# Attention 2 of a four-layer cross-attention kernel: the order of the score products, the keys and the turning of the maxima within a batch

## The chip, the cores and the metric

The kernel runs on one core of a Trainium2 chip. The metric is the device time in microseconds (us) of one execution. Each engine of the core (TensorE or PE for matmuls, VectorE or DVE, ScalarE or ACT, GpSimd or POOL, SyncE or SP for the transfers) works through its own instructions in program order; semaphores order the engines among each other.

## The reference, cut to what matters

Four layers follow one another on x (16 batches of 100 rows, width 256) with a context of 16 batches of 361 rows. The first layer has a causal self attention ("attention 1"), a cross attention ("attention 2") and a feed-forward part. The change touches the cross attention alone:

```python
q = x @ ca_q_W.T + ca_q_b
k = encoder_output @ ca_k_W.T + ca_k_b
v = encoder_output @ ca_v_W.T + ca_v_b
ca = _mha(q, k, v, c_Wq, c_bq, ..., causal=False)   # 16 heads of 16
x = _ln(x + ca, ln2_g, ln2_b)
```

Within `_mha` the scores of a head are `q k^T / 16`, a softmax over the 361 keys follows, and the result is multiplied by the values.

## The kernel before, in words

The kernel is built stage by stage; attention 2 is the stage `c0`. Each engine has a function that walks over the 16 batches of a stage and, in each batch, over one string of tokens, `ORDER["c0"]` (line 146). The string is the hand-written order: every engine picks out the tokens that concern it and issues its part of each, so the string sets the order of PE, DVE and ACT at once. POOL and SP have orders of their own.

What the tokens of `c0` do in batch b:

- **T0 to T7** are score products that serve only to find the maxima of the softmax, for the next batch b + 1 (`pe_tops`, line 511; matmul line 532). One T is a pair: two matmuls of 32 rows by 100 columns against 361 keys, in bf16, on two of the four 32-row strips of the array, into the two PSUM banks of one "double bank". T0 and T1 together use all four strips. On DVE the same token is one reduction of the pair to its row maxima (`dve_maxima`, line 1551; line 1571), which also gives the double bank free.
- **X** turns the finished maxima by a transpose on PE (`pe_turn`, line 558; line 563). It waits for the maximum of T7. On DVE, X spreads the result to the rows that the scores need (`dve_rows`, line 1573; line 1582).
- **R0 to R5** are the rounds of the real scores of batch b, in float32 (`pe_scores`, line 565; lines 589 and 593): first the maxima are subtracted by a matmul with ones, then the products are added. PE issues two rounds at each even token, into two double banks. On ACT each round is one exponential over both banks (`act_probs`, line 1195; line 1210), which gives them free. It is called "the exponential of R0" and so on below.
- **P1** and **p0** are the products of the probabilities with the values, second half of batch b - 1 and first half of batch b (`pe_values`, line 598; line 633). After P1, ACT copies the second heads out in two steps (`act_second`, line 1183; lines 1192 and 1193), and on DVE **n0** forms the sums and the reciprocal and **n1** the normalised result (`dve_normalise`, line 1587; lines 1603 to 1616).
- **V0 to V2** are the values of batch b + 1 (`pe_vals`, line 500; line 447), **K0** and **K1** the keys of batch b + 2 (`pe_keys`, line 489; line 497), both into one double bank that ACT empties in two copies for each half (`act_keys`, line 1155; lines 1160 and 1164).
- **F** is a slot for work of another kind ("fill": `pe_fill`, line 783; `dve_fill`, `act_fill`). A group is four batches and has 12 slots. Slots 0 and 1 hold the two output products w0 and w1 of the group before (`pe_out`, line 637), slot 3 a mean and slot 6 a variance of its normalisation; from slot `PRE_AT` on (3 before) stand the two query products q0 and q1 of the next group (not in the last group). The slots left hold nothing on PE.

So four kinds of batch follow one another: with w0 and w1 (batches 0, 4, 8, 12), with the mean and the queries (1, 5, 9; 13 has the mean alone), with the variance (2, 6, 10, 14), and without fill (3, 7, 11, 15). Batch 15 has no T, X, V or K, batch 14 no K. The variance of batch 2 and the w0, w1 and mean before it belong to attention 1.

T, R and K all take their double banks from one ring of three, in turn, in PE's order:

```python
lin = {"s0": Ring([4, 5, 6]), "c0": Ring([6, 7]), ...}
wide = {"s0": Ring([0, 2], 2), "c0": Ring([0, 2, 4], 2), ...}
```

`Ring.take` (line 338) makes PE wait until whoever reads the bank's content before has finished: DVE's maximum for a T, ACT's exponential for an R, ACT's copies for K. PE takes the banks of both rounds of an R token before it issues the first. So every T, R or K waits for the third double bank back. P0, V, X and the fill take single banks from a second ring of two.

In the order of before, R0 and R1 take the banks of T0 and T1; T3 takes that of R1, T4 that of R2, R4 and R5 those of R3 and T3, T5 that of T4, T6 that of R4, T7 that of R5, and K that of T5. In the order of after, R0 and R1 take the banks of the keys of the batch before and of T0, R2 and R3 those of T1 and R0, T2 that of R1, T3 that of R2, R4 and R5 those of R3 and T2, T4 that of T3, T5 that of R4, T6 that of R5, T7 that of T4, and K that of T5.

Of the kernel before, what the change touches and what calls it, by code (L numbers as in the profile page):

```python
# [118 lines left out]
for a in ATT.values():  # L119
# [23 lines left out]

ORDER = {
# [5 lines left out]
}  # L150
POST_AT = {"s0": 3, "c0": 0, "s1": 2, "c1": 0, "c2": 6}
PRE_AT = {"s0": 11, "c0": 3, "s1": 4, "c1": 3, "c2": 1}
NORM_OF = {"s0": "n1", "c0": "n2"}
AFTER = {"f0": "c0", "f1": "s1", "f2": "c1"}
FINAL = ("c2", B - 1)
# [44 lines left out]
def build(nc, book, x_in, ctx_in, vec_in, const_in, src_in, w0_in, w1_in, w2_in, tw_in, out, spill):  # L200
    known = book.known
    with ExitStack() as ctx:
# [461 lines left out]
        def together(*parts):  # L664

            for _ in itertools.zip_longest(*parts):
                yield
# [5 lines left out]
        def later(slots, part):  # L673
            for _ in range(slots):
                yield
            yield from part
# [59 lines left out]
        def pe_pre(pe, t, g):  # L736
            for which in ("q", "k") if ATT[t]["self"] else ("q",):
                for m in range(DC):
                    if t == "c2":
                        yield from pe_query(pe, t, g, m, which)  # L740
                    else:
                        for _ in pe_query(pe, t, g, m, which):
                            pass
                        yield
# [38 lines left out]
        def pe_fill(pe, t, g):  # L783
# [10 lines left out]
            if g + 1 < NG:  # L794
                parts.append(later(PRE_AT[t], pe_pre(pe, t, g + 1)))
            return together(*parts)
# [484 lines left out]
        def act_pre(act, t, g):  # L1281
            for which in ("q", "k") if ATT[t]["self"] else ("q",):
                for m in range(DC):
                    if t == "c2":
                        yield
                    act_query(act, t, g, m, which)
                    yield
# [26 lines left out]
        def act_fill(act, t, g):  # L1314
# [11 lines left out]
            if g + 1 < NG:  # L1326
                parts.append(later(PRE_AT[t], act_pre(act, t, g + 1)))
            return together(*parts)
# [1028 lines left out]
```

## Time and profile before

| what | value |
|---|---|
| median of 3 runs | 1533.06 us (1532.91 to 1533.58) |
| the profiled execution's own time | 1533.99 us |
| its span, first to last instruction | 1532.3 us |
| PE busy | 1459.3 us, 95% of the span |
| DVE busy | 759.5 us, 50% |
| ACT busy | 651.7 us, 43% |
| mean granted clock of PE | 0.991 of full speed |
| attention 2, batch 0 to the last R token of batch 15 | about 181 to 420 us of the span |

The times of the trace are microseconds from the start of the span. Matmuls are pipelined, so the end of one and the start of the next overlap a little; the text therefore takes the distance from start to start where it can.

### The profile page before, as it was taken

Reading aid. Unit: us, or ns where it says so; the run is one execution under the profiler, and the core shown is the slowest. Engines: PE = TensorE matmul, PEld = TensorE weight load, DVE = VectorE, ACT = ScalarE, POOL = GpSimd, SP = SyncE. Lnnn points to the kernel's source line nnn. Section 1 sums busy time; section 2 is a strip of 40 time slices with the busy share of each in tenths; the row PEclk is TensorE's granted clock in tenths of the full one; section 3 lists DMA queues with packets and bytes.
Section 4 is the critical chain, followed back from the end, with each engine's and each line's share of the span. In section 5 each row is a group of like instructions: output and inputs, shape, how many; then the busy total and the mean of one; then the engine's idle time right before and its main releaser. Section 6 shows DMA issues by size and latency. Waiting matters only on the chain.

```text
span 1532.3 us, 28708 instructions
## 1 busy us (share of the span) xinstructions
PE 1459.3 (95%) x12202; PEld 939.0 (61%) x12202; DVE 759.5 (50%) x1591; ACT 651.7 (43%) x1394; POOL 261.4 (17%) x443
## 2 busy tenths in 40 slices
PE   9999899999899999999999999999899999989998
PEld 8665556565555566555677765554566667655576
DVE  1576767777633365211233332323777777852132
ACT  2665555656643432111334432224555454443244
POOL 1443200101000010000112210000245544500000
PEclk9999999999999999999999999999999999999999
DMA  4321000000000100000200000000000000020032
GB/s 164 106 61 40 11 29 2 2 2 1 2 28 1 62 22 1 21 0 0 83 1 1 1 1 28 0 1 7 28 2 2 2 2 2 2 81 0 0 99 62
DMA packets 19562, 36.85 MB, mean 24 GB/s; under 512 B 2058, under 2 KB 17386, under 8 KB 18282
## 3 DMA queue, kind: packets, MB, share of 16 engines
q1 hardware_dynamic: 19434, 35.01, 6.9%
q8 instruction: 96, 1.57, 0.4%
q14 instruction: 32, 0.26, 0.1%
HBM read 33.36 MB, written 1.64 MB: 23 GB/s over the span
## 4 chain that ended last, share of the span: by engine, by line
PE 87%; DVE 6%; ACT 5%; issue 1%; DVEq 0%; ACTq 0%
PE psum L447 40%; PE psum L863 11%; PE psum L497 8%; PE psum L593 6%; PE psum L633 6%; DVE maxima L1571 3%; PE psum L589 3%; ACT probs L1210 3%; PE psum L532 2%; PE psum L968 2%; PE psum L996 1%; PE psum L977 1%; PE psum L1009 1%; PE psum L549 1%; PE psum L563 1%
## 5 line engine op out<-in xcount | busy, mean ns | idle before, releaser
L1571 DVE TENSOR_REDUCE maxima<-psum 100x2 f32<-100x722 f32 (+3 forms) x332 | 245.9, 760 | 144.4 <-PE psum L532 119.1
L447 PE MATMUL psum<-x_resid,weights 128*128 128x400 f32 x832 | 295.8, 506 | 3.0 <-ACT probs L1210 1.7
L447 PEld LDWEIGHTS psum<-x_resid,weights 128*128 128x128 f32 x832 | 157.4, 192 | 119.6 <-issue 5.8
L1210 ACT ACTIVATE probs<-psum 128x800 f32<-128x800 f32 (+3 forms) x224 | 168.0, 787 | 100.0 <-PE psum L593 99.8
L863 PE MATMUL psum<-weights 128*128 128x400 f32 x512 | 174.8, 499 | 0.7 <-DVE maxima L1571 0.7
L447 PE MATMUL psum<-weights,ctx_t 128*128 128x256 f32 (+1 forms) x576 | 157.4, 397 | 3.1 <-ACT ctx_t L1132 2.4
L863 PEld LDWEIGHTS psum<-weights 128*128 128x128 f32 x512 | 97.2, 190 | 75.1 <-DVE maxima L1571 0.8
L497 PE MATMUL psum<-ctx_t,weights 128*128 128x361 f32 x384 | 135.3, 478 | 1.6 <-DVE weights L1846 0.8
L447 PEld LDWEIGHTS psum<-weights,ctx_t 128*128 128x128 f32 (+1 forms) x576 | 99.8, 186 | 44.1 <-issue 10.7
L1132 ACT ACTIVATE weights<-psum 128x400 f32<-128x400 f32 (+2 forms) x80 | 37.9, 475 | 205.5 <-PE psum L447 205.4
L633 PE MATMUL psum<-probs,values 128*32 128x100 f32 (+5 forms) x3328 | 113.4, 255 | 0.9 <-DVE q_then_o L1629 0.3
L1181 ACT ACTIVATE values<-psum 128x256 f32<-128x256 f32 (+2 forms) x176 | 67.7, 385 | 109.2 <-PE psum L447 74.2
L2075 POOL TENSOR_TENSOR q_masked_bf<-q_then_o,ones 128x200 bf16<-128x200 f32 x48 | 25.2, 528 | 502.0 <-ACT q_then_o L1132 431.8
L1846 DVE TENSOR_TENSOR weights<-psum,weights 128x400 f32<-128x400 f32 x64 | 36.8, 574 | 134.9 <-PE psum L447 118.6
L633 PEld LDWEIGHTS psum<-probs,values 128*32 128x32 f32 (+5 forms) x3328 | 86.4, 115 | 24.3 <-issue 16.3
L593 PE MATMUL psum<-q_masked,keys 32*128 32x200 f32 (+4 forms) x1408 | 96.3, 332 | 0.0
L497 PEld LDWEIGHTS psum<-ctx_t,weights 128*128 128x128 f32 x384 | 68.9, 193 | 34.4 <-issue 6.1
L1132 ACT ACTIVATE weights<-psum,vectors 128x400 f32<-128x400 f32 x80 | 45.9, 592 | 96.1 <-PE psum L447 95.0
L593 PEld LDWEIGHTS psum<-q_masked,keys 32*128 32x128 f32 (+4 forms) x1408 | 79.2, 179 | 0.0
L2109 POOL TENSOR_TENSOR staged<-probs 128x400 f32<-128x400 f32 x46 | 47.4, 1030 | 145.6 <-ACT probs L1210 145.6
L532 PE MATMUL psum<-keys_bf,q_masked_bf 32*100 32x361 bf16 (+1 forms) x448 | 66.3, 348 | 3.8 <-ACT probs L1132 1.6
L1642 DVE TENSOR_TENSOR x_resid<-psum,x_resid 128x400 f32<-128x400 f32 x32 | 18.4, 575 | 103.7 <-PE psum L863 78.3
(168 smaller groups left out, 2076.0 us busy)
## 6 DMA issues: line engine op xcount, KB each, us to landing
weights<-in_w SPq DMA_DIRECT2D x2, 3072.0 KB, 9.6
staged<-in_ctx SPq DMA_DIRECT2D x32, 128.0 KB, 2.2
values<-in_ctx SPq DMA_DIRECT2D x32, 128.0 KB, 2.2
weights<-in_w SPq DMA_DIRECT2D x3, 1024.0 KB, 4.8
weights<-in_src SPq DMA_DIRECT2D x1, 2368.0 KB, 14.0
weights<-in_w SPq DMA_DIRECT2D x1, 2048.0 KB, 7.9
weights<-in_tw SPq DMA_DIRECT2D x2, 1024.0 KB, 5.1
staged<-in_ctx SPq DMA_DIRECT2D x16, 105.0 KB, 2.2
```

Of the source, the lines that this page charges most:

```text
L447: i = nc.tensor.matmul(PS[0:rows, bk, 0:n], lhs, rhs, start=k == 0, stop=k == len(terms) - 1)
L497: i = nc.tensor.matmul(PS[:, bk + m, 0:C], w(WN[t][1], c, m * P, (m + 1) * P), CT[:, b, c, :], start=c == 0, stop=c == DC - 1)
L532: i = nc.tensor.matmul(PS[0:S, bk + d, 0:C], queries_bf(t, b, i0 + d, c, e), keys_bf(t, b, i0 + d, c, e), start=True, stop=True)
L589: nc.tensor.matmul(PS[0:kn, bk, 0:len(of) * n], ONEB[rows, 0:kn], maxima.unsqueeze(2).broadcast_to([a["tile"], c1 - c0, chunks, n]), start ...
L593: i = nc.tensor.matmul(PS[0:kn, bk, m * n:(m + 1) * n], keys_of(t, b, i0 + d, c, a["keys"][kc][0], kn), queries_of(t, b, i0 + d, c), start ...
L633: mm = nc.tensor.matmul(PS[head_rows(t, i, e), bk, o:o + S], lhs, probs_of(t, b, i, c, kc, kn, e), start=kc == 0, stop=kc == lastk)
L863: i = nc.tensor.matmul(PS[:, bk, 0:N], w(wd, k, m * P, (m + 1) * P), hidden[:, k, :], start=k == 0, stop=k == 7)
L1132: nc.scalar.activation(out, PS[0:rows, bank(use), 0:n], func, **kw).then_inc(act_results, mark("act", point or f"{use} out"))
L1181: nc.scalar.activation(dst, src, ACT.Copy).then_inc(act_results, mark("act", f"{use} out"))
L1210: nc.scalar.activation(PT[0:kn, k % PROBS_KEPT, :, 0:n], PS[0:kn, bk:bk + 2, 0:n], ACT.Exp).then_inc(act_results, mark("act", f"{t} p{b} { ...
L1571: nc.vector.reduce_max(top, src, AX).then_inc(dve_results, mark("dve", f"{t} m{b} {j}"))
L2109: nc.gpsimd.tensor_tensor(to[:, :, c0:c1, :], parts[:, :, :, 0, :], parts[:, :, :, 1, :], ALU.add).then_inc(pool_results, mark("pool", f"{ ...
```

## The change

The string of tokens of `c0` is replaced, and the slot from which the queries stand goes from 3 to 2. Nothing else changes: the same instructions are issued, in another order. A batch opens with T0 and T1 where it opened with T0, T1 and T2; T2, T3 and T4 each stand alone among the other work, one place after where T3, T4 and T5 stood; T5 and T6 follow the first slot, T7 the second; V2 follows the third slot; X follows K1 where it stood between K0 and K1; n0 comes before T2 on DVE, n1 after T3; the three slots stand after T4, T6 and T7 where they stood after T5, T7 and p0.

```diff
 ORDER = {
...
-    "c0": "T0 T1 T2 P1 n0 n1 R0 R1 V0 R2 T3 R3 V1 T4 R4 R5 T5 F V2 T6 T7 F K0 X K1 p0 F",
+    "c0": "T0 T1 P1 n0 R0 R1 V0 R2 R3 T2 V1 T3 n1 R4 R5 T4 F T5 T6 F T7 F V2 K0 K1 X p0",
...
-PRE_AT = {"s0": 11, "c0": 3, "s1": 4, "c1": 3, "c2": 1}
+PRE_AT = {"s0": 11, "c0": 2, "s1": 4, "c1": 3, "c2": 1}
```

## Rows read from the trace of the kernel before

**Rows 1.** Waits of PE, 180 to 420 us: engine line, releaser: total, times, longest.

```profile
PE psum L589 <- DVE maxima L1571: 8.3, 14, 0.6
```

**Rows 2.** Timeline of PE, batch 7 (no fill): start, duration, line, operation, count, idle before.

```profile
291.38 0.51 PE L532 MATMUL psum<-keys_bf,q_masked_bf 32*100 32x361 bf16 x6
291.82 1.24 PE L633 MATMUL psum<-probs,values 128*32 128x100 f32 x48
293.65 0.35 PE L589 MATMUL psum<-max_rows,ones_bf 32*128 32x400 bf16 x4 [0.59 <-DVE maxima L1571]
...
294.61 1.13 PE L447 MATMUL psum<-weights,ctx_t 128*128 128x256 f32 x4
295.69 0.38 PE L589 MATMUL psum<-max_rows,ones_bf 32*105 32x400 bf16 x4
...
296.58 0.32 PE L532 MATMUL psum<-keys_bf,q_masked_bf 32*100 32x361 bf16 x2
296.83 1.13 PE L447 MATMUL psum<-weights,ctx_t 128*128 128x256 f32 x4
297.89 0.35 PE L532 MATMUL psum<-keys_bf,q_masked_bf 32*100 32x361 bf16 x2
298.40 0.35 PE L589 MATMUL psum<-max_rows,ones_bf 32*128 32x400 bf16 x4
...
299.54 1.11 PE L447 MATMUL psum<-weights,ctx_t 128*105 128x256 f32 x4
300.58 0.85 PE L532 MATMUL psum<-keys_bf,q_masked_bf 32*100 32x361 bf16 x4
...
304.24 1.25 PE L633 MATMUL psum<-probs,values 128*32 128x100 f32 x48
305.41 0.51 PE L532 MATMUL psum<-keys_bf,q_masked_bf 32*100 32x361 bf16 x6
```

**Rows 3.** Timeline of ACT, batch 7: second heads, then the exponentials by twos.

```profile
293.45 0.42 ACT L1193 ACTIVATE second_heads<-psum,constants 128x200 f32<-128x200 f32 x1
294.71 1.57 ACT L1210 ACTIVATE probs<-psum 128x800 f32<-128x800 f32 x2 [0.84 <-PE psum L593]
...
296.78 1.56 ACT L1210 ACTIVATE probs<-psum 105x800 f32<-105x800 f32 x2 [0.23 <-PE psum L593]
...
299.46 1.57 ACT L1210 ACTIVATE probs<-psum 128x800 f32<-128x800 f32 x2 [0.85 <-PE psum L593]
```

**Rows 4.** Timeline of DVE, batch 7: maxima of T0 to T2, start of n0, n1.

```profile
291.78 2.55 DVE L1571 TENSOR_REDUCE maxima<-psum 100x2 f32<-100x722 f32 x3 [1.65 <-PE psum L532]
294.24 0.42 DVE L1603 SCALAR_TENSOR_TENSOR second_heads<-psum,constants,second_heads 128x200 f32<-128x200 f32 x1
...
296.76 0.37 DVE L1616 TENSOR_TENSOR q_then_o<-second_heads,denoms 128x200 f32<-128x200 f32 x1
```

**Rows 5.** Timeline of PE, end of batch 4 (T6 T7, w1, K0) and start of batch 5.

```profile
254.27 0.36 PE L532 MATMUL psum<-keys_bf,q_masked_bf 32*100 32x361 bf16 x4
254.56 1.61 PE L447 MATMUL psum<-q_then_o,weights 128*128 128x400 f32 x4
256.01 1.38 PE L497 MATMUL psum<-ctx_t,weights 128*128 128x361 f32 x4
...
259.82 0.51 PE L532 MATMUL psum<-keys_bf,q_masked_bf 32*100 32x361 bf16 x6
```

**Rows 6.** Timeline of PE, batch 6 (variance): the variance, K0, X with its wait.

```profile
284.82 0.94 PE L447 MATMUL psum<-t,ones_mean 128*128 128x400 f32 x2
...
286.84 1.49 PE L497 MATMUL psum<-ctx_t,weights 128*128 128x361 f32 x4
288.73 0.30 PE L563 MATMUL psum<-constants,maxima 100*128 100x100 f32 x1 [0.41 <-DVE maxima L1571]
```

**Rows 7.** Timeline of PE, batch 14: X with its wait.

```profile
410.04 0.30 PE L563 MATMUL psum<-constants,maxima 100*128 100x100 f32 x1 [1.82 <-DVE maxima L1571]
```

**Rows 8.** Windows of 1 us, batch 15: length, engines' busy time, granted clock, DMA.

```profile
412.00:413.00 1.00, 1.00 (x32) 0.97 (x24) 0.00 (x0) 0.00 (x0) 0.00 (x0) 0.50 0.00 0
```

## The prediction, made before the changed kernel was run

> **What bounds the kernel now.** I began with the page's busy times, where PE is busy for almost the whole span, so time comes only from PE's idle spots or from its own work. The list of PE's waits between 180 and 420 us shows attention 2's largest: the first matmul of a round (line 589) waits for a maximum of DVE, 14 times, 8.3 us in total [rows 1], 0.59 us in each batch from 1 to 14. The timeline of PE in a batch without fill shows the place: T0, T1, T2, P1, the wait, R0 [rows 2]. R1 takes T1's bank, so R0 stands until T1's maximum is done: DVE starts the three maxima 0.40 us after PE starts T0 and needs 2.55 us for them [rows 2, 4], 0.82 from start to start and 0.91 for one; T1's ends 0.40 + 0.82 + 0.91 = 2.13 after T0's start, R0 starts at 2.27. In the batches with a variance X waits too [rows 6], and in batch 14 for longer [rows 7].
>
> **The clockwork, from the rows.** I count from PE's start of T0 (291.38). Before: P1 at 0.44, R0 at 2.27, V0 at 3.23, R2 at 4.31, T3 at 5.20, V1 at 5.45, T4 at 6.51, R4 at 7.02, V2 at 8.16 (after T5), T6 and T7 at 9.20, next T0 at 14.03 [rows 2]. ACT starts the exponential of R0 1.06 after R0; the first of a pair ends 0.84 after its start, the second 1.57 [rows 3]. The same holds for R2 (1.09) and R4 (1.06). So the exponentials of R1, R3 and R5 end 2.63 to 2.66 after their token's start. A waiting engine starts about 0.06 after the end it waits for: R3's exponential ends at 4.31 + 2.65 = 6.96, R4 starts at 7.02.
>
> **The change, step by step, in a batch without fill.** T0 and T1 cost 0.30, as two pairs in line do (254.27 to 254.56) [rows 5], in place of 0.44 for three. P1 takes 1.17 (304.24 to 305.41) [rows 2]. R0 now needs T0's maximum alone, done at 1.31, and the bank of the keys, which ACT empties while p0, T0, T1 and P1 run. It starts at 0.30 + 1.17 = 1.47, where it started at 2.27: **0.80 earlier**. V0 follows at 2.43, R2 at 3.51 (its banks: T1's maximum 2.13, R0's exponential 1.47 + 1.06 + 0.84 = 3.37), T2 at 4.40 (R1's exponential 4.10), V1 at 4.65, T3 at 5.71 (R2's exponential 5.44). R4 waits for R3's exponential, 3.51 + 2.65 + 0.06 = 6.22, as before.
>
> On DVE n0 now stands before T2's maximum, and behind n0 everything else of DVE queues. n0 waits for ACT's second heads, whose last ends 293.45 + 0.42, that is 2.05 after P1's start [rows 2, 3]: n0 starts at 0.30 + 2.05 + 0.06 = 2.41 and takes 2.52 (294.24 to 296.76) [rows 4]. T2's maximum runs from 4.93 to 5.84, in time for R5 (6.22). T3's runs from 6.11 to 7.02. T4 takes T3's bank: 7.02 + 0.06 = 7.08, and PE gets to it at 6.22 + 1.14 - 0.28 = 7.08 (R4 to V2 in rows 2 is two rounds and a lone pair, 1.14). This fits with nothing to spare. T4 ends at 7.36, where T5 ended at 8.16.
>
> From here the ring hits back. T5 takes R4's bank: 6.22 + 1.06 + 0.84 + 0.06 = 8.18, so PE stands 0.82. T6 takes R5's: 6.22 + 2.63 + 0.06 = 8.91, PE stands 0.48 after T5's 0.25. V2, which before lay between T5 and T6 and covered this, is now queued behind. T6 and T7 end at 9.21, V2 (1.04) at 10.25, and from K0 to the next T0 it is 3.81 where X does not wait (256.01 to 259.82) [rows 5]: 14.06 against 14.03. **Without fill the gain is 0** (-0.03).
>
> **With w0 and w1.** w0 takes 1.45 [rows 5] and covers T5's and T6's wait. The gain is the 0.80, less 0.28 for T7, which now stands alone between two pieces of fill (a lone T3 takes 0.25 to the next start [rows 2], a block of two pairs 0.30 [rows 5]), less 0.07 because w0 needs n1, which now follows T3's maximum (7.02 + 0.37 [rows 4] + 0.06 = 7.45 against 7.36): 0.45. q0 moves in here from the next batch, at equal cost.
> On the lone pair row and rule differ. A third pair in line costs 0.44 - 0.30 = 0.14 [rows 2, 5]; two pairs between 128-row work cost 0.30, both changes of tiling within it [rows 5].
> The Trainium skill, "TensorEngine Tiling (Array Packing)", Tiling Modes, says that a change of the tiling mode drains TensorE; it gives no time, and no row here shows a drain by itself. By that rule a lone pair pays what a block pays, by the row of three in line 0.14; four batches differ by 0.56 us in all.
> I keep 0.28, since T7's neighbours are 128-row work as that block's are, and 0.14 as the lower end.
>
> **With the mean and q1.** Over 2 us of fill stand after T4 (q1 is of w's shape, 1.45 [rows 5]; a mean's product lasts 0.94 [rows 6]) and cover both waits; T5, T6 and T7 in line cost 0.44 in place of 0.30: 0.80 - 0.14 = 0.66.
>
> **With the variance.** Before, X waited for T7's maximum; K0 to the next T0 took 291.38 - 286.84 = 4.54 [rows 2, 6], 0.73 over the 3.81. After, X stands behind K1, which ends at about 12.9 (K0 from 10.25, two halves of 1.38 [rows 5]). On DVE, T6's maximum ends at 10.31, then comes the normalisation's scaling, two operations on twice n1's elements, by estimate 1.1 us (at most four times n1's 0.37, 1.5), then T7's maximum, done by 12.7 at the latest: X no longer waits. Before: 8.16 + 2.02 (284.82 to 286.84) + 4.54 = 14.72; after: the variance ends at 8.30 [rows 6], T6 still starts at 8.91, and the batch ends at 14.06. Gain 0.66.
>
> **The ends of the stage.** Batch 13 (mean without queries): 0.66, less 0.12, because T5's maximum now queues behind the mean's subtraction (8.39 + 1.1 + 0.91 = 10.4) and K0 waits for it: 0.54. Batch 14 has no K to cover X: before, T6 and T7 started at 8.16 + 2.02 - 0.30 = 9.88 and X came 0.40 + 0.82 + 0.91 + 0.06 later, at 12.07; now the scaling stands before T7's maximum, 10.22 + 1.1 + 0.91 + 0.06 = 12.29. That is 0.22 lost. Batch 15 has neither T nor X: 0.
>
> **What else is moved.** No DMA is issued by a moved token. SP's weight loads wait for products of the stage's end and come a few us earlier, long before their use; POOL's masks wait for the queries and R5, which come no later. ACT runs the normalisation's last step ahead of V2's and the keys' copies in batches 2, 6 and 10; R0 needs the keys' bank 2.6 us after K1's end (12.9 to 14.06 + 1.47), so this is covered; without that cover each tenth of lateness would cost 0.3 us in all. X itself costs between nothing and its whole 0.30 [rows 6] more after K1 than between the keys, over 14 batches 0 to 4.2 us; I take 0.04 each, 0.5, since the 3.81 from K0 to T0 is already two keys of 1.38 and a p0 of 1.17 less 0.12 of overlap, that is, X's neighbours hide it, and p0 needs nothing that K1 did not have.
>
> **The sum.** 4 x 0.45 + 3 x 0.66 + 3 x 0.66 + 0.54 - 3 x 0.03 - 0.22 = 6.0 us, less 0.5 for X: 5.5 us. The profiled execution took 1533.99, which would become 1528.5; against the median of 1533.06 it is **1527.5 us**.
>
> **Rivals.**
> 1. *The gain is given back in the ring.* T4 fits with no margin. If DVE comes to T3 0.4 us later than I lay out (the second heads' copy on ACT is what n0 waits for), T4 comes late in every batch by that, 14 x 0.4 = 5.6 us, and nothing is left: 1533.0, within 0.2% (3.1 us, about what a measurement of this kernel can tell from no change). For it: DVE's new idle spot before n0. Against it: the copy's row gives n0's start as laid out, and DVE is idle for 1.65 us before T0's maximum [rows 4], so nothing of the batch before reaches into it.
> 2. *The clock falls.* In a batch without fill PE stands 0.82 and 0.48 us with one lone pair between; before, the 0.59 and the wait within T6 and T7 (0.85 for what takes 0.30) lay 7 us apart [rows 2, 5]. After X's wait of 1.82 us [rows 7] the granted clock went to 0.50, 1.2 GHz in place of 2.4 [rows 8], for over 3 us; each us at half speed loses half a us, so such a fall costs about 1.7. If it decides wherever T5 and T6 both wait, in batches 2, 3, 6, 7, 10, 11 and 13, it costs 7 x 1.7 = 11.9: 1533.1 - 5.5 + 11.9 = 1539.5, **slower**. It decides when two waits that sum to 1.3 us act on the clock as one of 1.82. Against it: each of the two waits is less than half of the 1.82 that stood before the fall.
> 3. *The first wait does not go.* If the keys' bank comes free no sooner than T1's maximum did, R0 stays at 2.27, and the single pairs cost 14 x 0.14 to 0.28: 1533 + 3 = 1536. Against it: by the same layout K1's copies have 2.6 us from K1's end to R0.
>
> **Chances.** The layout as forecast 0.72 (0.70 of it faster by over 0.2%, the rest within). Given back in the ring 0.16, within. The clock 0.08, of which 0.07 slower. The first wait stays 0.04, half of it slower. Faster 0.70, same 0.21, slower 0.09. The forecast's own ends are 1526.4 (T7 at 0.14, no cost of X) and 1531.3 (X at its whole 0.30); the clock's falls, one after batch 14's wait among them, may come or go with the times of the waits, 1.7 us each. The range reaches down past the first and up to the given-back case: 1523.5 to 1533.
>
> **What would show it.** Right: the 14 waits of line 589 for a maximum are gone; T5 and T6 in batches without fill show waits for exponentials (line 1210) of some 0.8 and 0.5; the 0.41 before X is gone except in batch 14; from T0 to T0 it is about 14.05 in batches 6 and 7 alike. Wrong: a wait for maxima before T4, a granted clock of 0.5 within attention 2, or an R0 that waits for the keys' copies.

## The result, and the profile after

The changed kernel took 1526.14 us in the median of 20 runs (1523.25 to 1535.63), the kernel before 1533.22 us in 20 runs beside it: a ratio of 0.9959, 95% interval 0.995 to 0.9967. That is 7.1 us, or 0.41%, faster. In a second session the ratio was 0.9963 (0.995 to 0.9977), 5.2 us. The profiled execution took 1528.51 us, 5.5 us less than that of before, with a span of 1526.8 us.

The page of the changed kernel: the chain that ended last, by engine, then two groups of instructions (busy and mean ns, then idle time before them and its releaser).

```profile
PE 88%; ACT 6%; DVE 5%; issue 1%; DMA 0%; SPq 0%; DVEq 0%; ACTq 0%
...
L1571 DVE TENSOR_REDUCE maxima<-psum 100x2 f32<-100x722 f32 (+3 forms) x332 | 245.7, 758 | 119.7 <-PE psum L532 95.8
...
L532 PE MATMUL psum<-keys_bf,q_masked_bf 32*100 32x361 bf16 (+1 forms) x448 | 67.7, 349 | 7.2 <-ACT probs L1210 4.7
```

PE is still the bound. DVE reduces as many maxima as before, and line 532, the score pairs, now waits for exponentials. Where those waits are, the list of PE's waits between 180 and 420 us says (engine line, releaser: total, times, longest):

```profile
PE psum L532 <- ACT probs L1210: 4.7, 10, 0.8
PE psum L589 <- ACT probs L1210: 4.3, 17, 1.0
PE psum L563 <- DVE maxima L1571: 1.9, 1, 1.9
```

The 14 waits of line 589 for a maximum, 8.3 us [rows 1], are gone from the list. The 10 new waits of line 532 are T5 and T6. X (line 563) waits once, in batch 14. Of the 17 waits of line 589, two (0.94 and 1.02) lie in batch 15; the other 15 are R4's, 0.16 each.

The timeline of PE shows it place by place: first the end of batch 6 (variance), then batch 7 (no fill), to its end.

```profile
282.35 0.94 PE L447 MATMUL psum<-t,ones_mean 128*128 128x400 f32 x2
283.21 0.36 PE L532 MATMUL psum<-keys_bf,q_masked_bf 32*100 32x361 bf16 x2
283.90 0.36 PE L532 MATMUL psum<-keys_bf,q_masked_bf 32*100 32x361 bf16 x4 [0.33 <-ACT probs L1210]
...
287.57 0.25 PE L563 MATMUL psum<-constants,maxima 100*128 100x100 f32 x1
...
288.92 0.36 PE L532 MATMUL psum<-keys_bf,q_masked_bf 32*100 32x361 bf16 x4
289.21 1.24 PE L633 MATMUL psum<-probs,values 128*32 128x100 f32 x48
290.39 0.35 PE L589 MATMUL psum<-max_rows,ones_bf 32*128 32x400 bf16 x4
...
295.14 0.35 PE L589 MATMUL psum<-max_rows,ones_bf 32*128 32x400 bf16 x4 [0.16 <-ACT probs L1210]
...
296.00 0.35 PE L532 MATMUL psum<-keys_bf,q_masked_bf 32*100 32x361 bf16 x2
297.10 0.35 PE L532 MATMUL psum<-keys_bf,q_masked_bf 32*100 32x361 bf16 x2 [0.75 <-ACT probs L1210]
297.83 0.36 PE L532 MATMUL psum<-keys_bf,q_masked_bf 32*100 32x361 bf16 x4 [0.37 <-ACT probs L1210]
298.12 1.11 PE L447 MATMUL psum<-weights,ctx_t 128*105 128x256 f32 x4
299.07 2.59 PE L497 MATMUL psum<-ctx_t,weights 128*128 128x361 f32 x8
301.50 0.25 PE L563 MATMUL psum<-constants,maxima 100*128 100x100 f32 x1
301.68 1.24 PE L633 MATMUL psum<-probs,values 128*32 128x100 f32 x48
302.86 0.36 PE L532 MATMUL psum<-keys_bf,q_masked_bf 32*100 32x361 bf16 x4
```

Against [rows 2]: P1 follows two pairs, R0 starts 1.47 after T0 where it started 2.27 after it, without a wait. The time comes back to PE at T5 (0.75) and T6 (0.37), where no fill stands. From T0 to T0 it is 13.94 here (14.03 before). In batch 6 it is 13.93 (14.72 before): X has lost its wait of 0.41 [rows 6], and of the two waits only T6's 0.33 is there, since the variance lies before T5.

Batch 14, answering to [rows 7]: the wait before X is there still, and the values behind it take 3.33 where batch 14 of before shows 3.05.

```profile
404.77 0.30 PE L563 MATMUL psum<-constants,maxima 100*128 100x100 f32 x1 [1.89 <-DVE maxima L1571]
405.09 3.33 PE L633 MATMUL psum<-probs,values 128*32 128x100 f32 x96
```

The windows of 1 us right after it show why (length, busy time of PE, its weight loads, DVE, ACT and POOL, then granted clock, DMA): half speed, as in [rows 8].

```profile
406.00:407.00 1.00, 1.00 (x36) 1.00 (x32) 0.00 (x0) 0.00 (x0) 0.00 (x0) 0.56 0.06 16
407.00:408.00 1.00, 1.00 (x32) 1.00 (x28) 0.00 (x0) 0.00 (x0) 0.00 (x0) 0.50 0.00 0
```

For all that follows, the distance from R0 of one batch to R0 of the next is the measure, taken from the trace of each kernel (rows in hundredths may give 0.01 more or less). It repeats to 0.01 us between the two profiled executions of the changed kernel (209.82 from batch 0 to batch 14 in both), so it tells apart what the times can't. Batch 14 itself, where the clock falls, is 14.31 in the one and 14.16 in the other. Batches 0 to 3, then 12 to 14:

| kernel | 0 | 1 | 2 | 3 | ... | 12 | 13 | 14 | 0 to 14 |
|---|---|---|---|---|---|---|---|---|---|
| before | 16.11 | 16.84 | 15.40 | 14.03 | | 16.11 | 14.73 | 13.02 | 216.65 |
| after | 17.17 | 14.83 | 14.37 | 13.94 | | 15.75 | 14.16 | 14.31 | 209.82 |

(Batch 0 now has q0, 1.45, that batch 1 had.) From T0 of batch 0 to R0 of batch 15 it is 232.13 before and 225.78 after: **6.35 us** less (6.50 by the second profile), which both measured differences, 7.1 and 5.2 us, hold within their intervals. The profiled execution shows 5.5, because its stage begins 1.44 us later and what follows it is 0.6 us shorter. In the profiles of the kernels below the stage begins anywhere from 180.2 to 182.5.

### The profile page after: what moved, and what is told of

Its sections match the earlier page's. It is cut to its first block, busy times and chain, and to the rows that moved or that the text cites. A ratio compares the mean times of both kernels' runs of the same rounds, so it can differ in the third digit from the quotient of the medians.

```text
span 1526.8 us, 28706 instructions
## 1 busy us (share of the span) xinstructions
PE 1458.5 (96%) x12202; PEld 940.4 (62%) x12202; DVE 757.5 (50%) x1591; ACT 652.2 (43%) x1394; POOL 261.4 (17%) x443
## 3 DMA queue, kind: packets, MB, share of 16 engines
HBM read 33.36 MB, written 1.64 MB: 23 GB/s over the span
## 4 chain that ended last, share of the span: by engine, by line
PE 88%; ACT 6%; DVE 5%; issue 1%; DMA 0%; SPq 0%; DVEq 0%; ACTq 0%
PE psum L447 40%; PE psum L863 11%; PE psum L497 8%; PE psum L633 7%; PE psum L593 6%; ACT probs L1210 3%; PE psum L589 3%; PE psum L532 2%; PE psum L968 2%; PE psum L996 1%; PE psum L977 1%; PE psum L1009 1%; DVE maxima L1571 1%; PE psum L549 1%; PE psum L627 1%
## 5 line engine op out<-in xcount | busy, mean ns | idle before, releaser
L1582 DVE TENSOR_TENSOR max_rows<-psum,constants 128x400 bf16<-128x400 f32 (+1 forms) x80 | 39.1, 488 | 68.9 <-PE psum L563 68.9
```

## The experiments

Theory: the short opening takes away R0's wait, X behind K1 takes away X's wait, and what is gained in batches without fill goes back to the ring at T5 and T6. The rivals are those of the prediction, and for each part that it does nothing.

**1. X alone.** The kernel before, X moved behind K1, nothing else.

```diff
-    "c0": "T0 T1 T2 P1 n0 n1 R0 R1 V0 R2 T3 R3 V1 T4 R4 R5 T5 F V2 T6 T7 F K0 X K1 p0 F",
+    "c0": "T0 T1 T2 P1 n0 n1 R0 R1 V0 R2 T3 R3 V1 T4 R4 R5 T5 F V2 T6 T7 F K0 K1 X p0 F",
```

> The kernel before with X put behind K1 and nothing else. My theory: X's waits go, so from K0 to the next T0 each batch takes 3.81 us: batches 2, 6, 10 and 13 gain 0.73 each, batches 3, 7 and 11 gain 0.23 each, 3.6 us in all; the 14 waits of R0 stay as they are. T0 of batch 0 to T0 of batch 14 becomes 213.2 us (216.84 before), the time about 1529.6. Rival A (the later turning comes back as a longer wait of R0, since DVE's rows come later too): no gain, 1533. Rival B (X costs its whole 0.30 behind K1): 4.2 lost against 3.6 won, 1533.8.

Measured: 1529.24 us, ratio 0.9977 (0.9968 to 0.9985) to the 1532.74 of before in that session, 3.5 us faster. The variance batches went from 14.72 to 14.08 (batch 2 from 15.40 to 14.75), batch 13 from 14.73 to 14.07, the batches without fill from 14.03 to 13.88; the others moved by 0.03 at most, and 0 to 14 is 213.39, 3.3 less where 3.6 was expected. Rivals A and B are out. Its waits of PE, same stretch:

```profile
PE psum L589 <- DVE maxima L1571: 8.3, 14, 0.6
...
PE psum L563 <- DVE maxima L1571: 1.8, 1, 1.8
```

So about half of the whole gain is X's move, and it does not touch R0's 14 waits. The 0.15 in batches without fill was a wait too. Batch 7 of before, the maxima of T6 and T7 on DVE, then K0 and X on PE:

```profile
300.98 1.73 DVE L1571 TENSOR_REDUCE maxima<-psum 100x2 f32<-100x722 f32 x2 [0.41 <-PE psum L532]
```

```profile
301.37 1.48 PE L497 MATMUL psum<-ctx_t,weights 128*128 128x361 f32 x4
302.76 0.30 PE L563 MATMUL psum<-constants,maxima 100*128 100x100 f32 x1
```

T7's maximum ends at 302.71 and X starts 0.05 behind it, 1.39 after K0, where it comes 1.21 after K0 in batch 4, in which it is not late. (Some 0.1 of the difference is K0's place behind a pair, see experiment 5.) The list of waits did not name it.

**2. X back between the keys.** The changed kernel with K0 X K1.

```diff
-    "c0": "T0 T1 P1 n0 R0 R1 V0 R2 R3 T2 V1 T3 n1 R4 R5 T4 F T5 T6 F T7 F V2 K0 K1 X p0",
+    "c0": "T0 T1 P1 n0 R0 R1 V0 R2 R3 T2 V1 T3 n1 R4 R5 T4 F T5 T6 F T7 F V2 K0 X K1 p0",
```

> The changed kernel with X put back between K0 and K1. My theory: X then waits for T7's maximum wherever other work of DVE stands before it: about 1.0 us in batch 2, 0.75 in batches 6 and 10, 0.55 in batch 13, 0.5 in batches 1, 5 and 9, nothing where there is no fill or w0 and w1: 4.5 us more than the changed kernel, about 1530.6. Rival A (only the four waits of before come back, 0.73 each): 2.9 more, 1529.0. Rival B (the place of X is worth nothing once the opening is short): 1526.1.

Measured: 1532.15 us, ratio 0.9994 (0.9985 to 1.0002): no difference from before can be told. Waits of PE, one row: X's are back.

```profile
PE psum L563 <- DVE maxima L1571: 4.5, 5, 1.9
```

Batches 6 and 10 lose 0.92, batches 1, 5 and 9 0.40 each, batch 13 0.39, batch 2 1.15; batches without fill 0.02 each. That is 4.7 us up to batch 14, as expected (4.5). In the new order T7's maximum is the late one, so X's place is worth more than in the old (4.7 against the 3.3 of experiment 1, 216.65 less 213.39). The 0.02 is the clean price of X's place where X waits for nothing.

This profile showed something besides. In batch 3, behind the same two waits as in any batch without fill, the clock fell. (Ahead of them, X of batch 2 had waited 1.12; X of batch 6, ahead of batch 7, waited 0.67.) Timeline of PE, then the windows:

```profile
238.84 0.35 PE L532 MATMUL psum<-keys_bf,q_masked_bf 32*100 32x361 bf16 x2 [0.75 <-ACT probs L1210]
239.57 0.48 PE L532 MATMUL psum<-keys_bf,q_masked_bf 32*100 32x361 bf16 x4 [0.37 <-ACT probs L1210]
239.98 2.04 PE L447 MATMUL psum<-weights,ctx_t 128*105 128x256 f32 x4
```

```profile
238.00:239.00 1.00, 0.25 (x4) 0.12 (x2) 0.87 (x1) 1.00 (x2) 0.94 (x2) 1.00 0.00 0
239.00:240.00 1.00, 0.63 (x7) 0.15 (x5) 0.81 (x2) 0.52 (x1) 0.72 (x1) 0.84 0.00 0
240.00:241.00 1.00, 1.00 (x7) 0.74 (x4) 1.00 (x3) 0.00 (x0) 0.00 (x0) 0.50 0.00 0
```

V2 takes 2.04 where it takes 1.11, and the batch 15.60 where batch 7 of this profile, with the same waits, takes 13.96: 1.64 us for one fall.

**3. The queries at slot 3.** The changed kernel, the queries one slot later, as before.

```diff
-PRE_AT = {"s0": 11, "c0": 2, "s1": 4, "c1": 3, "c2": 1}
+PRE_AT = {"s0": 11, "c0": 3, "s1": 4, "c1": 3, "c2": 1}
```

> The changed kernel with the queries from slot 3 again. My theory: q0 goes back to the batch with the mean, where T7 then stands alone behind q1; the same work, one more lone pair in three batches, 0.1 to 0.3 each: 0 to 0.9 us more, within what the runs can tell, about 1526.6. Rival (the queries are what covers the waits for exponentials): two batches' waits of 1.1 us would open in each group, 3 us more, 1529.

Measured: 1528.45 us, ratio 0.997 (0.9959 to 0.9981). Batches 0 and 1 together take 32.22 in place of 32.00, 4 and 5 32.18 in place of 31.94: 0.24 for each of three groups, 0.7 us, within the expected 0 to 0.9; the other batches stand as in the changed kernel, but for batch 11. That one took 15.62 in place of 13.93: another fall of the clock behind T5 and T6. The ratio is 0.0011 over that of the changed kernel, 1.7 us and so more than 0.7, but the intervals overlap. Three of its six runs show a mean clock of 0.990 and 1529.4 us or more, the others 0.992 to 0.993 and 1527.5 us or less. That the rest of the difference is such falls is argued from this; only one run has a trace.

**4. The opening alone.** The kernel before with the new opening, n0 and n1, the singles in their new places, the first slot behind T4, V2 ahead of T5; X stays between the keys, the queries at slot 3.

```diff
-    "c0": "T0 T1 T2 P1 n0 n1 R0 R1 V0 R2 T3 R3 V1 T4 R4 R5 T5 F V2 T6 T7 F K0 X K1 p0 F",
+    "c0": "T0 T1 P1 n0 R0 R1 V0 R2 R3 T2 V1 T3 n1 R4 R5 T4 F V2 T5 T6 T7 F K0 X K1 p0 F",
```

> The short opening alone: every T one place later, slots, V2 and X where they stood (V2 between T4 and T5). My theory: R0 starts 0.80 earlier in every batch, but K0 then waits for T5's maximum and X for T7's, since V2 now stands ahead of three pairs: nothing is won without fill and with the variance, about 0.5 in each batch with w0 and w1 or with the mean: 3 to 4 us faster than before, about 1529.6, with new waits of K0 (line 497) of about 0.5 and of X (line 563) of 0.4 or more. Rival (R0's wait is the gain, and where V2 and X stand does not matter): 14 x 0.66 = 9.2 faster, 1524.

Measured: 1527.93 us, ratio 0.9967 (0.9955 to 0.9978), 4.8 us faster; 0 to 14 is 212.24, 4.4 less, near the 3 to 4 expected and far from the rival's 9.2. Batches with w0 and w1, and those with mean and queries, gain 0.65 each (15.46, 16.18); variance (14.74) and no fill (14.05) gain nothing. Waits of PE:

```profile
PE psum L497 <- DVE maxima L1571: 4.9, 7, 0.9
...
PE psum L563 <- DVE maxima L1571: 3.1, 5, 2.5
```

The wait of R0 is gone, as in the change. Where V2 covers T5's and T6's waits, the time comes back one step later: K0 (line 497) waits for T5's maximum, because T5, T6 and T7 now stand in line behind V2. In the seven batches 2, 3, 6, 7, 10, 11 and 13 the gain goes back in this way. With V2 behind T7, as in the change, most of it goes back at T5 and T6: against X alone (experiment 1), batches without fill take 13.94 for 13.88, those with the variance 13.93 for 14.07.

**5 and 6. V2 behind T5, V2 ahead of T5**, both with X behind K1 and the queries at slot 3. They ask which of the two waits is the cheaper.

```diff
-    "c0": "T0 T1 P1 n0 R0 R1 V0 R2 R3 T2 V1 T3 n1 R4 R5 T4 F T5 T6 F T7 F V2 K0 K1 X p0",
+    "c0": "T0 T1 P1 n0 R0 R1 V0 R2 R3 T2 V1 T3 n1 R4 R5 T4 F T5 V2 T6 T7 F K0 K1 X p0 F",
...
-    "c0": "T0 T1 P1 n0 R0 R1 V0 R2 R3 T2 V1 T3 n1 R4 R5 T4 F T5 T6 F T7 F V2 K0 K1 X p0",
+    "c0": "T0 T1 P1 n0 R0 R1 V0 R2 R3 T2 V1 T3 n1 R4 R5 T4 F V2 T5 T6 T7 F K0 K1 X p0 F",
```

> The changed kernel with V2 moved between T5 and T6, where it covers T6's wait for the exponential of R5; T7 follows T6 at once, and the slots stand after T4, after T7 and after p0, with the queries from slot 3. My theory: T5 keeps its wait of 0.75, T6's is gone. A batch without fill takes 13.45 us (13.94 in the changed kernel), one with the variance 13.45 (13.93), one with w0 and w1 15.55, one with the mean and queries 16.3 (the two together 31.85 against 31.94); batch 14's X comes about 0.6 earlier, as the scaling stands behind T7's maximum. R0 of batch 0 to R0 of batch 14: 206.7 us (209.82), the time 3 to 4 us under the changed kernel's. Rival (another wait ends last in these batches, K0 for T5's maximum or X for T7's): 13.9 as now, and no gain.

> The same with V2 ahead of T5, which covers T5's wait too. My theory: T5 then comes too late for K0, which takes its bank, and K0 waits for T5's maximum: 13.55 us in a batch without fill (K0 waits 0.5), 14.3 with the variance (K0 waits 0.9), 15.45 with w0 and w1, 16.2 with the mean and queries; R0 of batch 0 to R0 of batch 14 about 208.5 us, the time 1 to 2 us under the changed kernel's and above the kernel with V2 behind T5. Rival (only the waits for exponentials matter, so more cover is better): 12.8 us without fill, and faster than the kernel with V2 behind T5 by 2 us or more.

The changed kernel ran beside them, for the same median of before (1532.35):

> The changed kernel itself, unchanged, beside the two below. My theory of the spread: its stage takes 6.3 us less than before's in every execution that has no fall of the clock within it, and in some executions the clock falls in a batch whose T5 and T6 both wait for exponentials, at 1.65 us each (the run with X between had one in batch 3, the run with the queries at slot 3 one in batch 11): median 6 to 7 us under before, single runs 1.5 to 3 us apart. Rival (the 7.1 us of the first runs are all the change's): 7 us under before again, and no run of it near before's.

Measured: the changed kernel 1527.12 us (0.9963, 0.995 to 0.9977); V2 behind T5 1524.75 us (0.995, 0.9938 to 0.9963); V2 ahead of T5 1525.21 us (0.9953, 0.994 to 0.9967). From batch 0 to 14: 209.82, 209.43 and 209.26. Without fill the three take 13.94, 13.69 and 13.65. So one wait in place of two pays 0.25 in these batches. For V2 behind T5 I had expected 13.45, and 206.7 from batch 0 to 14: the direction was right, but 0.4 of the 3.1 expected came. Timeline of PE of that kernel, batch 7:

```profile
295.46 0.35 PE L532 MATMUL psum<-keys_bf,q_masked_bf 32*100 32x361 bf16 x2 [0.75 <-ACT probs L1210]
295.74 1.11 PE L447 MATMUL psum<-weights,ctx_t 128*105 128x256 f32 x4
296.78 0.36 PE L532 MATMUL psum<-keys_bf,q_masked_bf 32*100 32x361 bf16 x4
297.07 2.70 PE L497 MATMUL psum<-ctx_t,weights 128*128 128x361 f32 x8
...
300.96 0.36 PE L532 MATMUL psum<-keys_bf,q_masked_bf 32*100 32x361 bf16 x4
```

T6's wait is gone, but V2 takes 1.04 to the next start and K0 to T0 3.89, where the changed kernel has 0.95 and 3.79: V2 again stands ahead of 32-row pairs, and K0 behind them. From T5 to the next start it is 0.28 where it was 0.73: of these 0.45, 0.2 goes into the seams, the places where PE changes between 32-row pairs and 128-row work. This kernel also loses 0.23 in each pair of batches with w0, w1, mean and queries, since the queries are back at slot 3 (experiment 3).

V2 ahead of T5 waits as laid out, at K0 for T5's maximum, 0.49 without fill and 0.85 with the variance (its list of waits has the row of experiment 4: 4.9, 7, 0.9). But it does not lose with w0, w1, mean and queries: batches 4 and 5 take 31.59 there and 31.94 in the changed kernel, and 0 to 14 is 0.17 under V2 behind T5, not above it as I had expected; the times do not tell the two apart. Since experiment 4 differs from it in X's place alone, it shows the change in parts: the opening takes 216.65 to 212.24, X behind K1 to 209.26, and what the change does beyond that (V2 behind T7, the slots, the queries) gives 0.56 back, to 209.82.

The medians of the two are 1.9 to 2.4 us better than the changed kernel's, of which the batches hold 0.4 to 0.6. Batch 14, 12.72 and 13.07 in place of 14.16, holds another 1.1 to 1.4 in these profiles. About 1.0 of that is the clock: X to the next R0 takes 2.45 in both and 3.44 in the changed kernel's, for no fall followed X's wait, though it was 1.8 and 2.5. The rest is X itself, which comes 0.5 earlier with V2 behind T5. Whether the runs without a trace have fewer falls too is open.

**7. n0 behind the rounds.** What the missing margin of T4 would cost: n0, and with it ACT's second heads, one place later.

```diff
-    "c0": "T0 T1 P1 n0 R0 R1 V0 R2 R3 T2 V1 T3 n1 R4 R5 T4 F T5 T6 F T7 F V2 K0 K1 X p0",
+    "c0": "T0 T1 P1 R0 R1 n0 V0 R2 R3 T2 V1 T3 n1 R4 R5 T4 F T5 T6 F T7 F V2 K0 K1 X p0",
```

> The changed kernel with n0 moved behind R0 and R1, so that ACT copies the second heads after the exponential of R1 and DVE starts n0 later. It prices the first rival of the prediction (n0 late, everything of DVE behind it late). My theory: n0 starts 2.6 us later in each batch, T2's maximum follows at 7.5 to 8.4 us after T0 and R4 waits for it, since R5 takes T2's bank: R4 starts about 2.1 us later in all of batches 0 to 14, a batch without fill takes 16 us, the time is about 30 us more, 1557, with waits of line 589 for maxima of about 2 us, 15 times. Rival (DVE has slack enough behind n0): within 2 us of the changed kernel.

Measured, in a single run: 1575.71 us, 42 over the kernel before beside it (1533.64), and so some 48 over the changed kernel. Waits of PE, 180 to 470 us, then the timeline of batch 5:

```profile
PE psum L589 <- DVE maxima L1571: 17.7, 15, 1.2
PE psum L447 <- DVE second_heads L1604: 14.3, 15, 1.0
```

```profile
279.69 1.13 PE L447 MATMUL psum<-weights,ctx_t 128*128 128x256 f32 x4 [0.93 <-DVE second_heads L1604]
...
282.28 0.52 PE L589 MATMUL psum<-max_rows,ones_bf 32*128 32x400 bf16 x4 [1.18 <-DVE maxima L1571]
```

ACT copies the second heads only after the exponentials of R0 and R1 (278.33, in the changed order before them), so n0 starts 4.89 after T0 in place of 2.48. T2's maximum queues behind n0, and R4 and R5 wait for it, 1.2 us in each batch. The other wait was not foreseen: V1 wants a single bank that n0 still reads, 0.95 in each batch. The two add up to 32 us, near the 30 expected, but by luck: the wait foreseen was 2.1 in each batch and came out at 1.2, the other was not in the sum. The rest is the clock: 11 falls in 8 of the batches 0 to 13 (a stretch of 7 us counted as two), at 1.65 each some 18 us. One of them stands behind R4's wait in batch 5: from 283 to 285 the granted clock is 0.50. So n0's place is worth a great deal. Of the two places tried for n0 the change has the better, with nothing to spare at T4.

**8. Two orders.** The changed order in the first two batches of each group, where fill covers T5 and T6 and q0 fits, the order of experiment 5 in the last two.

```diff
+LATE_HALF = "T0 T1 P1 n0 R0 R1 V0 R2 R3 T2 V1 T3 n1 R4 R5 T4 F T5 V2 T6 T7 F K0 K1 X p0 F"
...
-    pieces = [(x[0].upper() if x[0] in "sd" else x[0], int(x[1:]) if x[1:] else 0) for x in ORDER[t].split() if b % 2 or x[0] not in "sd"]
+    pieces = [(x[0].upper() if x[0] in "sd" else x[0], int(x[1:]) if x[1:] else 0) for x in (LATE_HALF if t == "c0" and b % 4 > 1 else ORDER[t]).split() if b % 2 or x[0] not in "sd"]
```

> The changed order in the first two batches of each group, the order with V2 between T5 and T6 in the last two (those with the variance and without fill). My theory, from the two kernels' own batches: 17.12 and 14.82 in the first two, 13.74 and 13.69 in the last two, where the changed kernel has 13.93 and 13.94; R0 of batch 0 to R0 of batch 14: 208.8 us (209.82 in the changed kernel, 209.43 with V2 between in all batches), batch 14 itself 12.7 to 14.2 by whether the clock falls behind its X; the time 1 to 2.5 us under the changed kernel, about 1524.5. Rival (what the order of one batch wins, the next gives back at the seam between the two orders): 209.8 and no gain.

Measured: 1524.68 us, ratio 0.9945 (0.9933 to 0.9956), the lowest of all, though not apart from experiment 5's 0.995, and 9.0 us below before. The batches are the best of both (17.12, 14.83, 13.74, 13.69), nothing is lost where the orders meet, and 0 to 14 is 208.74, 1.1 less than the changed kernel. It beats the kernel before; against the changed kernel the batches show it faster, while the intervals of the times still overlap (0.9933 to 0.9956 and 0.995 to 0.9967). The order of experiment 6 in the first two batches of a group, 31.59 in place of 31.94, was not tried. Its batch 14 had the fall of the clock (14.22), behind a wait of 1.82, the same as in experiment 5, where none followed.

## Why the prediction was right, and where it was off

It said 1527.5 us, in a range of 1523.5 to 1533.0, and faster with a chance of 0.70. The result is 1526.14, faster. By its own steps, from T0 to T0 (batch 14: to R0 of batch 15):

| batches | gain predicted | gain measured |
|---|---|---|
| 0 + 1, 4 + 5, 8 + 9 (w0, w1, mean, queries) | 3.33 | 2.99 |
| 2, 6, 10 (variance) | 1.98 | 2.62 |
| 3, 7, 11 (no fill) | -0.09 | 0.28 |
| 12 | 0.45 | 0.36 |
| 13 | 0.54 | 0.57 |
| 14 | -0.22 | -0.49 |
| X behind K1 | -0.5 | within the rows above |
| sum | 5.5 | 6.3 |

- **The sum** came near in part because the misses cancel: 0.5 for X, 0.64 and 0.37 in the variance batches and those without fill on one side, 0.34, 0.09 and 0.27 on the other.
- **The opening.** Right to 0.01. R0 stands at 1.47, V0 at 2.42, R2 at 3.52, R4 at 6.22, T4 at 7.08, T5 at 8.18, T6 at 8.91, as laid out. Experiment 4 shows the opening to be worth 0.65 where fill covers what follows.
- **The ring hits back.** Right: 10 waits of 0.75 and 0.3 to 0.4, for the exponentials of R4 and R5.
- **DVE behind n0.** Right. Timeline of DVE, batch 6 (T0 at 274.99): n0, T2's maximum, T3's, n1, T4's; then the scaling and T7's maximum.

```profile
277.47 0.43 DVE L1603 SCALAR_TENSOR_TENSOR second_heads<-psum,constants,second_heads 128x200 f32<-128x200 f32 x1 [0.35 <-ACT second_heads L1193]
...
279.88 0.85 DVE L1571 TENSOR_REDUCE maxima<-psum 100x2 f32<-100x722 f32 x1
281.10 0.91 DVE L1571 TENSOR_REDUCE maxima<-psum 100x2 f32<-100x722 f32 x1 [0.37 <-PE psum L532]
...
285.25 1.05 DVE L1705 TENSOR_TENSOR t<-t 128x400 f32<-128x400 f32 x2
286.22 0.90 DVE L1571 TENSOR_REDUCE maxima<-psum 100x2 f32<-100x722 f32 x1
```

T3's maximum ends at 7.02 after T0 and T4 (282.07) starts at 7.08, with no wait named: rival 1 did not happen. The scaling took 1.05 for the two, where 1.1 was estimated, and T7's maximum ends at 287.12, 0.45 ahead of X.
- **X behind K1, the term that was mis-sized most.** 0.04 a batch was taken as a cost. K0 to T0 is 3.79 (3.81 before), and experiment 2 gives X's place as 0.02 where nothing waits, in favour of the new one. In batches without fill X had been late by some 0.15 that the list of waits did not show, and the prediction, which saw waits only where the list named them, gave it no name: experiment 1 measured 0.15 to 0.16. Its sum did not miss this, for the lateness lies in the 14.03 it compared with. But "nothing" there is two things: X's move wins 0.15, the rest of the change loses 0.06 (13.88 to 13.94).
- **The seams between 32-row pairs and 128-row work, the other one.** T7 alone was to cost 0.28, 0.14 at the least. In batch 0, PE's timeline shows w1, T7, q0, V2 and the keys:

```profile
192.00 1.61 PE L447 MATMUL psum<-q_then_o,weights 128*128 128x400 f32 x4
193.54 0.36 PE L532 MATMUL psum<-keys_bf,q_masked_bf 32*100 32x361 bf16 x2
193.82 1.61 PE L447 MATMUL psum<-x_resid,weights 128*128 128x400 f32 x4
195.27 1.03 PE L447 MATMUL psum<-weights,ctx_t 128*105 128x256 f32 x4
196.14 2.59 PE L497 MATMUL psum<-ctx_t,weights 128*128 128x361 f32 x8
```

T7 to the next start is 0.28, as taken. But w1 needs 1.54 to reach T7, and w0 as much to reach T5 (batch 12: 370.02 to 371.56), while behind a pair and ahead of 128-row work such a product needs 1.45 (q0 here, and w1 in [rows 5]). The work behind a pair pays as well: V2 takes 0.87 here, between q0 and K0, 0.95 behind a pair (batch 7) and 1.04 with pairs on both sides [rows 2]. So each change between the two kinds costs some 0.09, and this order has two more of them in a batch with w0 and w1: T7 alone costs 0.46 there, not 0.28. The 0.07 laid out for n1 did not come (in batch 4 n1 ends 7.29 after T0, w0 starts at 7.36). With K0 to T0 at 3.79, batch 12 gains 0.45 - 0.18 + 0.07 + 0.02 = 0.36. V2's 0.95 in place of 1.04, with the same 0.02, is why batches without fill came out at 13.94 and not 14.06. The Trainium skill, "TensorEngine Tiling (Array Packing)", Tiling Modes, says that a change of the tiling mode drains TensorE; the rows agree with it, with some 0.09 us at each change, which the prediction looked for in the pair's own row alone. That the 0.09 is this drain no run here shows.
- **Batch 2** was put down with the variance batches (0.66); it gained 1.03, from 15.40 to 14.37. Its variance is another stage's, and it was not read by itself: four products in place of two, 1.55 to the next start (222.10 to 223.65), which cover T6's wait as well as T5's.
- **Batch 13** came out right (0.57 for 0.54) by luck. The prediction took it as a batch whose fill covers both waits; the mean alone (0.87) leaves T6 a wait of 0.32. On the other side it left out that X had waited here too, 0.41 as in the variance batches (395.32), and no longer does.
- **Batch 14.** X came 12.20 after T0 (12.07 before): 0.13 lost where 0.22 was laid out. The remainder of 0.49 is the clock, which fell earlier, by the 3.33 of the values against 3.05.
- **Rival 2, the clock.** Not in the profile of the changed kernel, whose clock stays up in batches 0 to 13, so there its place in the sum was rightly nothing. But falls behind two such waits do occur: batch 3 of experiment 2, batch 11 of experiment 3, and behind longer waits 11 times in experiment 7, at the price it was given (1.7; 1.65 measured). It comes now and then, not in all seven batches, and is not settled for the runs without a trace: one of the 20 runs of the changed kernel took 1535.63 us at a mean clock of 0.989, longer than before's median.
- **Rival 3** did not happen: R0 does not wait for the keys' copies.
- **The median** is 1.4 us below the forecast: 0.8 is the sum of the table. The rest is no more than the measurement leaves open, as gains of 7.1 and 5.2 us in two sessions show.

## What to carry to other kernels

Where engines run in order around a ring of buffers, lay out the new order against every release, on every engine, from one T0 to the next; the wait that is taken away here comes back at the next buffer unless other work stands there, and the layout gave the place and size of it to 0.1 us in the batches of the change. Where it left out a seam it was off by 0.24 (experiment 5), and where it left out a ring by a whole wait (V1 in experiment 7). Count a seam between narrow and wide matmuls in the work on both sides, not in the narrow row alone, and look for lateness in distances from start to start, since short waits are not listed. When batches differ in what can cover a wait, give each kind the order that suits it.

## What the runs showed that was not expected

- Behind two waits of 0.75 and 0.37 us with one narrow pair between them the granted clock fell to 0.50 in one batch and stayed at 1.00 in another of the same execution (experiment 2, batches 3 and 7). Behind X in batch 14 a wait of 1.82 was followed by a fall in one kernel (experiment 8) and not in another (experiment 5), and one of 2.49 by none (experiments 4 and 6). The end of the stage, batches 14 and 15, shows two falls in the profile of before and in both of the changed kernel, one in that of experiment 8 and none in those of experiments 4, 5 and 6. Which it is, no run here lets one foretell; a fall costs about 1.65 us.
- Between runs of one kernel the time goes with the mean clock: before, 1530.1 us at 0.994 and 1533.4 to 1535.3 at 0.991. So the medians of before differ by 1.3 us between sessions (1532.35 to 1533.64) and the gain of the change by 1.9, while the distances from batch to batch repeat to 0.01.
- The last bank that n0 holds lies in the second ring, the one of single banks: 2.4 us more before n0 stopped a product of quite another kind, V1, by 0.95 in every batch.
